# Second attention: scores made twice, maxima folded into the queries, four heads at a time

## The edit

The second attention becomes one pass over 16 groups of four heads, eight of each batch element. Queries and keys are written with 32 columns a head: 16 of data, then zeros for queries and ones for keys. So four heads fill 128 rows once transposed, in plain float32, with no stacks. The scores are made twice. The first ones (queries as rows) serve only for the maxima: one VectorE operation masks a strip, writes it back over itself in PSUM and stores the negated maximum in column 16 of the query's head. That tile of queries is transposed a second time (`turn(g.q1, p, "m_turned")`), ScalarE copies it out of PSUM, and the second scores come out with keys as rows and the maximum already taken off, since row 16 of the keys is one. ScalarE takes the exponential of two heads at a time, and GpSimd sets the part above the diagonal to zero. Nothing is transposed between the exponentials and the values. The first scores of the next four are issued ahead of the second transposition. Six banks hold both kinds of scores in turn; one bank serves all transpositions, one the output. In the projections the scratch tiles move to other places, the weights have a ring of 12 slots where there were 4, and GpSimd fills the padding; the last stage reads its attention result from `g.y`.

```diff
+        rows = GateRows(nc, ctx, g, "rows1", g.gate0, (1,), g.bank[6:8],
+                        out=g.q1[:, 0:1, :].rearrange("p n (b d) -> p n b d", b=B))
+        norm = Norm(nc, ctx, g, "n2", 1, 0, gate=rows, xn=g.y, hf=g.v1[:, :, :, :].rearrange("p t h w -> p (t h w)")
+                    [:, 0:NT * D].rearrange("p (k n) -> p k n", k=KT))
         w = [sb(f"w_{p}", [P, 3, KT, D], F32R) for p in ("hi", "lo")]
         chunks = Weights(nc, ctx, g, "p1", [(weights[c * KT + k], w[0][:, c, k, :], w[1][:, c, k, :])
+                                            for c in range(3) for k in range(KT)], 3 * KT,
+                         raw=g.k1[:, 0:6, :].rearrange("p t (a n) -> p (t a) n", n=512))
         trig = sb("trig", [P, 2, 2, TT])
...
+        by_cos, by_sin = g.y[:, 0:2, :], g.y[:, 2:4, :]
...
+            for x, one in ((g.q1, 0.0), (g.k1, 1.0)):
+                rest = x[:, :, :].rearrange("p t (h s) -> p (t h) s", s=PAD)[:, :, HD1:]
+                pool.memset(rest, one).then_inc(s_["padded"], 1)
...
-def layer1_attention(nc, g, b):
+def layer1_attention(nc, g):
...
+        sem = lambda n: g.sem(f"a1_{n}")
+        HG = P // PAD
+        PER_B = H1 // HG
+        FOURS = B * PER_B
+        S_PARTS = ((0, 1), (2,), (3,))
+        T_PARTS = ((0,), (1, 3), (2,))
+        S_COL = (0, P, 0, 0)
+        T_COL = (0, 0, 0, 3 * P)
+        P_COL = (0, T, 2 * T, T + 3 * P)
+        T_WIDE = (T, T, 2 * P)
+        P_PART = (0, T, 2 * T)
+        q_t = sb("q_t", [P, 2, T])
+        q_m = sb("q_m", [P, 2, T])
+        k_t = sb("k_t", [P, 3, T])
+        probs = sb("probs", [P, 2, HG, 2 * T + 2 * P])
...
+        FIRST_BANK = {("S", 0): 0, ("T", 0): 4, ("S", 1): 2, ("T", 1): 0, ("S", 2): 4, ("T", 2): 2}
...
+            def turn(src, n, name):
+                for t in range(TT):
+                    mm = pe.transpose(turn_bank[:, t * P:(t + 1) * P], src[:, tile(n, t), columns(n)], g.ident[:, :])
+                mm.then_inc(s_[name], 1)
...
+            def emptied(kind, n, part):
+                for half in range(2):
+                    if before[kind, n, part, half]:
+                        pe.wait_ge(*consumed(*before[kind, n, part, half]))
+            def score(n, part):
+                if part == 0:
+                    pe.wait_ge(s_["q_taken"], n + 1)
+                    pe.wait_ge(s_["k_taken"], n + 1)
+                emptied("S", n, part)
+                for u in S_PARTS[part]:
+                    for i in range(HG):
+                        mm = pe.matmul(g.wide[:, bank("S", part, i), S_COL[u]:S_COL[u] + (u + 1) * P],
+                                       q_t[rows(i, HD1), n % 2, u * P:(u + 1) * P],
+                                       k_t[rows(i, HD1), n % 3, 0:(u + 1) * P], start=True, stop=True)
                 mm.then_inc(s_["scores"], 1)
+            def flipped(n, part):
+                if part == 0:
+                    pe.wait_ge(s_["m_taken"], n + 1)
+                emptied("T", n, part)
+                for j in T_PARTS[part]:
+                    for i in range(HG):
+                        mm = pe.matmul(g.wide[:, bank("T", part, i), T_COL[j]:T_COL[j] + T - j * P],
+                                       k_t[rows(i, HD1 + 1), n % 3, j * P:(j + 1) * P],
+                                       q_m[rows(i, HD1 + 1), n % 2, j * P:], start=True, stop=True)
+                mm.then_inc(s_["flipped"], 1)
+            def values(n, j, last):
+                if j == 0 and n:
+                    pe.wait_ge(s_["out_t"], n)
+                pe.wait_ge(s_["chosen"], n * TT + (0, 1, 3, 2)[j] + 1)
                 for i in range(HG):
+                    mm = pe.matmul(out_bank[rows(i, VW), j * P:], g.v1[:, tile(n, j), n % PER_B * HG + i, :],
+                                   probs[:, n % 2, i, P_COL[j]:P_COL[j] + T - j * P], start=(j == 0), stop=last)
+                if last:
                     mm.then_inc(s_["pv"], 1)
...
+            for p in range(-2, FOURS + 1):
+                here, nxt, after, old = 0 <= p < FOURS, 0 <= p + 1 < FOURS, p + 2 < FOURS, 0 <= p - 1
+                if nxt:
+                    score(p + 1, 0)
+                if here:
+                    pe.wait_ge(s_["maxed"], max_count["S", p, 2, 1])
+                    bank_left(p - 1, min(p + 2, FOURS), min(p + 2, FOURS), 0)
+                    turn(g.q1, p, "m_turned")
+                    flipped(p, 0)
+                if old:
+                    values(p - 1, 2, True)
+                if nxt:
+                    score(p + 1, 1)
+                if here:
+                    flipped(p, 1)
+                if old:
+                    bank_left(p - 1, 0, min(p + 2, FOURS), min(p + 1, FOURS))
+                    back(p - 1)
+                if here:
+                    values(p, 0, False)
+                if after:
+                    bank_left(p, 0, p + 2, p + 1)
+                    turn(g.q1, p + 2, "q_turned")
+                if nxt:
+                    score(p + 1, 2)
+                if here:
+                    flipped(p, 2)
+                    values(p, 1, False)
+                    values(p, 3, False)
+                if after:
+                    bank_left(0, p + 3, 0, 0)
+                    turn(g.k1, p + 2, "k_turned")
         @block.scalar
         def _(act):
+            def exponential(n, part):
+                if part == 0 and n >= 2:
+                    act.wait_ge(s_["pv"], n - 1)
+                act.wait_ge(s_["flipped"], n * len(T_PARTS) + part + 1)
+                for half in range(2):
+                    a = bank("T", part, 2 * half)
+                    act.activation(probs[:, n % 2, 2 * half:2 * half + 2, P_PART[part]:P_PART[part] + T_WIDE[part]],
+                                   g.wide[:, a:a + 2, 0:T_WIDE[part]], ACT.Exp).then_inc(s_["exped"], 1)
...
+            def take_m(n):
+                act.wait_ge(s_["m_turned"], n + 1)
+                if n >= 2:
+                    act.wait_ge(s_["flipped"], (n - 1) * len(T_PARTS))
+                act.activation(q_m[:, n % 2, :], turn_bank[:, :], ACT.Copy).then_inc(s_["m_taken"], 1)
...
+            for p in range(-2, FOURS + 1):
+                here, after, old = 0 <= p < FOURS, p + 2 < FOURS, 0 <= p - 1
+                if here:
+                    take_m(p)
+                    exponential(p, 0)
+                if old:
+                    take_out(p - 1)
+                if here:
+                    exponential(p, 1)
+                if after:
+                    take_q(p + 2)
+                if here:
+                    exponential(p, 2)
+                if after:
+                    take_k(p + 2)
         @block.vector
         def _(dve):
+            def maxima(n, part):
+                dve.wait_ge(s_["scores"], n * len(S_PARTS) + part + 1)
+                for half in range(2):
+                    for i in (2 * half, 2 * half + 1):
+                        for u in S_PARTS[part]:
+                            w = (u + 1) * P
+                            at = (n % PER_B * HG + i) * PAD + HD1
+                            unmasked = g.wide[:, bank("S", part, i), S_COL[u]:S_COL[u] + w]
+                            dve.tensor_tensor_reduce(out=unmasked, in0=unmasked, in1=g.shade[:, TT * P - w:], scale=-1.0,
+                                                     scalar=-NEG, op0=ALU.add, op1=ALU.min,
+                                                     accum_out=g.q1[:, tile(n, u), at:at + 1])\
+                               .then_inc(s_["maxed"], 1)
...
+            for p in range(-2, FOURS + 1):
+                nxt, old = 0 <= p + 1 < FOURS, 0 <= p - 1
+                if nxt:
+                    maxima(p + 1, 0)
+                    maxima(p + 1, 1)
+                if old:
+                    finish(p - 1)
+                if nxt:
+                    maxima(p + 1, 2)
+        @block.gpsimd
+        def _(pool):
+            for n in range(FOURS):
+                for c, j in enumerate((0, 1, 3, 2)):
+                    part = (0, 1, 2, 1)[j]
+                    pool.wait_ge(s_["exped"], (n * len(T_PARTS) + part + 1) * 2)
+                    diagonal = probs[:, n % 2, :, P_COL[j]:P_COL[j] + P]
+                    pool.affine_select(out=diagonal, in_=diagonal, compare_op=ALU.is_ge, fill=0.0, base=0,
+                                       pattern=[[0, HG], [1, P]], channel_multiplier=-1).then_inc(s_["chosen"], 1)
...
-        g.q1 = sb("q1", [P, NT, D])
-        g.v1 = sb("v1", [P, NT, H1, VW])
-        g.k1 = g.y
+        g.q1, g.k1 = (sb(n, [P, NT, H1 * PAD]) for n in ("q1", "k1"))
+        values = ctx.enter_context(ExitStack())
+        g.v1 = values.enter_context(nc.sbuf_tensor("v1", [P, NT, H1, VW], F32))
         part = ctx.enter_context(ExitStack())
         operands(part, "attention1")
         layer1_projections(nc, g, a["l1_chunks"], a["rope1"])
         part.close()
-        for b in range(B):
-            layer1_attention(nc, g, b)
+        layer1_attention(nc, g)
+        values.close()
```

(167 more changed lines are left out.)

73 lines of the change are left out of this document (17 added, 56 removed).

## The computation

```python
h = _layernorm(x, axis=-1) * (1 + ca) + sa
...
xq = (x @ wq.T).reshape(B, T, n_heads, hd)   # n_heads 32, hd 16
xk = (x @ wk.T).reshape(B, T, n_heads, hd)
xv = (x @ wv.T).reshape(B, T, n_heads, hd)
xq = rotary_pos_emb(xq)
xk = rotary_pos_emb(xk)
scores = jnp.einsum('bqhd,bkhd->bhqk', xq, xk) * scale
scores = jnp.where(causal[None, None], scores, NEG_INF)
probs = jax.nn.softmax(scores.astype(jnp.float32), axis=-1).astype(xq.dtype)
out = jnp.einsum('bhqk,bkhd->bqhd', probs, xv).reshape(B, T, C)
return out @ wo.T
```

## Where the time went without the edit

| | |
|---|---|
| time, median of 3 | 1845.21 us |
| the profiled execution's own time | 1844.38 us |
| its span in the profile | 1842.6 us |
| TensorE matmuls busy | 1596.8 us (87%) |
| TensorE weight loads busy | 1227.6 us (67%) |
| VectorE busy | 1093.5 us (59%) |
| ScalarE busy | 892.8 us (48%) |
| GpSimd busy | 490.8 us (27%) |
| mean granted TensorE clock | 0.939 |

### Profiler output for the unedited kernel

How to read it: one execution, slowest core, us unless ns; L and a number is a source line. 1 busy time by engine, 2 the same in 40 slices (tenths; PEclk the granted TensorE clock), 3 DMA queues, 4 the chain that set the end, 5 groups by cost and what they waited for, 6 DMA issues and landing times. The chain is left out here.

```text
span 1842.6 us, 24696 instructions
## 1 busy us (share of the span) xinstructions
PE 1596.8 (87%) x8344; PEld 1227.6 (67%) x8344; DVE 1093.5 (59%) x2287; ACT 892.8 (48%) x1940; POOL 490.8 (27%) x407
## 2 busy tenths in 40 slices
PE   6799999999999999987479999996697887788858
PEld 1587788878877887775348888855575445444647
DVE  5566666666666666664644545446527666666344
ACT  2476667666766666664212222211416555555141
POOL 0653425343434334230212213112630000000350
PEclk9899999999999999999569999998798999899879
DMA  5210101010101001000122212200100000000011
GB/s 186 88 44 9 47 1 49 15 41 12 41 24 35 18 12 41 1 1 1 47 70 63 91 51 74 80 17 23 46 1 1 1 1 1 1 1 1 23 63 46
DMA packets 34704, 63.16 MB, mean 34 GB/s; under 512 B 4621, under 2 KB 4621, under 8 KB 34595
## 3 DMA queue, kind: packets, MB, share of 16 engines
q1 hardware_dynamic: 33875, 61.70, 10.8%
q10 hardware_dynamic: 720, 0.06, 0.0%
HBM read 59.64 MB, written 2.11 MB: 34 GB/s over the span
## 5 line engine op out<-in xcount | busy, mean ns | idle before, releaser
L544 POOL TENSOR_TENSOR a_turned<-a_by_cos,a_by_sin 128x512 f32<-128x512 f32 x80 | 103.1, 1289 | 406.4 <-DVE a_by_sin L726 406.4
L684 ACT ACTIVATE a_probs<-a_probs,a_negmax 128x128 f32<-128x128 f32 (+3 forms) x256 | 143.1, 559 | 126.3 <-DVE a_negmax L743 125.1
L1428 ACT ACTIVATE a_stack_probs<-banks,a_negmax 128x128 f32<-128x128 f32 (+3 forms) x256 | 120.8, 524 | 114.6 <-DVE a_negmax L1480 114.0
L743 DVE CUSTOM_DVE_ANT_0 a_probs<-banks,shade 128x128 f32<-128x128 f32 (+3 forms) x256 | 124.5, 486 | 72.9 <-PE banks L96 69.4
L1347 PE MATMUL banks<-ident,a_stack_probs 128*128 128x128 f32 x640 | 105.4, 292 | 50.7 <-ACT a_stack_probs L1428 25.0
L692 ACT ACTIVATE a_probs<-a_probs,a_rsum 128x128 f32<-128x128 f32 (+3 forms) x256 | 140.8, 550 | 0.0
L1480 DVE TENSOR_REDUCE a_negmax<-banks 128x2 f32<-128x256 f32 (+3 forms) x128 | 105.2, 822 | 60.0 <-PE banks L1336 58.9
L936 POOL TENSOR_TENSOR e_w_lo<-e_raw,e_w_hi 128x512 fp32r<-128x512 f32 x54 | 72.2, 1357 | 248.7 <-ACT e_w_hi L930 248.7
L759 DVE TENSOR_TENSOR a_pt_lo<-banks,a_pt_hi 128x512 fp32r<-128x512 f32 x160 | 105.3, 682 | 33.8 <-ACT a_pt_hi L699 32.8
L726 DVE TENSOR_TENSOR a_by_sin<-a_plain,a_table 64x512 f32<-64x512 f32 x160 | 119.2, 745 | 2.2
L94 PE MATMUL banks<-a_wo_hi,a_o_hi 128*128 128x512 f32 x256 | 107.1, 418 | 15.0 <-issue 15.0
(11 more groups left out here) (264 smaller groups left out, 4306.8 us busy)
## 6 DMA issues: line engine op xcount, KB each, us to landing
a_raw<-in_chunks SPq DMA_DIRECT2D x72, 256.0 KB, 2.7
e_raw<-in_expert_chunks SPq DMA_DIRECT2D x54, 256.0 KB, 2.8
m_wmod<-in_wmod SPq DMA_DIRECT2D x6, 1024.0 KB, 12.9
m_wmod<-in_wmod SPq DMA_DIRECT2D x24, 256.0 KB, 3.7
p_raw<-in_l_chunks SPq DMA_DIRECT2D x12, 256.0 KB, 2.9
x_first<-in_x SPq DMA_DIRECT2D x8, 256.0 KB, 7.2
a_raw<-in_wv_chunks SPq DMA_DIRECT2D x8, 256.0 KB, 2.6
x<-in_x SPq DMA_DIRECT2D x8, 256.0 KB, 4.7
```

Source lines behind the costliest of these rows:

```text
L684: act.activation(p_, p_, ACT.Exp, scale=-1.0, bias=negmax[:, n % ring:n % ring + 1], accum_out=rowsum[:, n % ring:n % ring + 1]).then_inc( ...
L743: dve.tensor_tensor_reduce(out=probs[:, unit % 2, h, 0:w], in0=score_banks[n % 3][:, 0:w], in1=g.shade[:, TT * P - w:], scale=-1.0, scalar ...
L1428: act.activation(probs[:, s % 2 * 2 + i, row[u]:row[u] + (u + 1) * P], score_banks[:, n % 2 * 2 + i, 0:(u + 1) * P], ACT.Exp, bias=negmax[ ...
```

## Measured

Change in run time: +2.2%.

The change made the kernel slower: 1885.76 us (median of 4 executions, 1881.0 to 1891.75) against 1845.93 us, a ratio of 1.0216 (95% interval 1.0185 to 1.0248). The profiled execution took 1891.75 us and has a span of 1890.0 us, 47.4 us more than before. The mean granted clock of TensorE fell from 0.939 to 0.873.

The account below looks back on a forecast made before the run. Three engines at 8 to 10 us each plus some 2.5 us of bank handovers and waits give 12.5 us for four heads, 215 us for the attention with filling and draining; 1845 - 114 is about 1731 us, 8 in 10 between 1695 and 1775.

Parts of the forecast that it names:

- the work taken away: Second attention: both stack stages, one drain, the transpositions of probabilities and their copies go; with the new loop, 114 us saved.
- 9.7 and 8.2 were forecast: Four heads: VectorE 9 us of mask-and-maximum plus about 0.7 to finish; ScalarE 5.8 us of exponentials plus 2.4 of copies.
- 0.7 us for four heads, 512 wide: TensorE, second attention: 512-wide float32 products for four heads at once take about 0.7 us in four groups of columns.
- 12.5 us for four heads: Second attention's loop: three engines with 8 to 10 us each, plus some 2.5 us; 16 of them 200 us.
- TensorE's own work: Second attention, four heads: two sets of scores, the values and 16 transpositions, about 10 us if four row groups overlap.
- waits, put at 2.5 us: Four heads: six banks handed between engines, the wait for the maxima, the second transposition and its copy add some 2.5 us.
- this handing over of banks: Second attention: six banks handed between three engines, counted within the some 2.5 us added for four heads.
- The way that the prediction named for a slower kernel: Row groups don't overlap in float32: TensorE about 20 us for four heads, attention 340 us, kernel 1857 us; slower had chance 0.07.
- Padding and the longer ring of weights: Projections: padding and the longer weight ring change them by about 1 us either way.
- these reads: Second attention, VectorE: an accumulator read of 0.08 us with each of 16 mask-and-maximum operations, within 9 us for four heads.

## Review

### Why the prediction was wrong

The prediction forecast 1731 us, 114 us faster; the kernel took 1885.76 us, 40 us slower than before. What it said of the work taken away holds: VectorE and ScalarE lost 88 and 74 us of busy time in the second attention, and for four heads they took 8.2 and 7.3 us where 9.7 and 8.2 were forecast. The stage still took 369 us where 215 were forecast and 329 had been.

1. **The main cause is TensorE's clock, and the failed step is that matmul times read at a granted clock of 0.93 were carried over to a stage that was then granted 0.59.** The prediction priced the score products by the value products of the kernel before (0.7 us for four heads, 512 wide, which point 3 comes back to) and never asked whether the new ones would keep the clock. With the products contracting over all 32 rows of each head's group in place of 16 or 17, the added rows of the queries being zero, nothing else altered and the same number of matmuls, the clock in the stage rose to 0.90, TensorE's busy time fell from 285 to 194 us and the kernel took 1806.9 us: 79 us less, and 2.0% faster than the kernel before (ratio 0.9799, 0.978 to 0.9819; that kernel took 1843.7 us beside it). So the low products turned a gain of 37 us into a loss of 40. With all rows in the second scores alone it took 1857.9 us at a clock of 0.73, so both kinds of product count.

2. The rival explanation, that short idle gaps in the new order let the clock fall, doesn't hold: with all 32 rows TensorE idled for 32% of the stage, more than the 23% after the change, at the higher clock. Before the change it was idle for 21% at 0.92. The Trainium skill (TensorE: Matmul & The Clock Gate, Part 1) says that the gate is set "based on how busy the PE has been recently". Read as the share of time in which matmuls run, this case's trace disagrees: 77% busy went with 0.59 and 68% with 0.90. Adding full-height matmuls ahead of the transpositions raised the clock too, from 0.60 to 0.74, but cost more than it gave (1905.9 us, one execution).

3. The second failed step is the length of the loop at a good clock, 12.5 us for four heads. With all 32 rows it took 16.9 us, which over 16 groups is 70 us, almost all of the 76 us that this kernel still lies above the forecast. Of the 4.4 us, about 2.1 are TensorE's own work, put at 10 us and measured at 12.1 (194.35 us over 16). Here a reading failed: the 0.7 us for four heads, 512 wide, is half of what the kernel before shows. Its 512-wide values had 40 records in 7.0 us (1460 to 1540 us), and a float32 product has two records, so these are five sets of four heads at 1.4 us. The values of all widths in the second attention before:

```profile
L1359 PE MATMUL banks<-a_pt,v 128*17 128x128 f32 (+3 forms) x512 | 50.9, 480 | 0.0
```

   That is 3.2 us for four heads, and three such sets, two of scores and one of values, would have been put at 9.5 us. With all 32 rows they took 9.8: 3.5 and 3.3 for the scores (56.4 and 52.7 us over 16) and 2.95 for the values. By the halved price they come to an estimated 5.3 us, 0.7 us times the 2.5 that the four widths add up to, times three. That the 10 us was only 2.1 short is in part luck, since the 4.7 us that it then leaves for 16 transpositions was too much: these took 2.9 (46.6 us over 16, some of it beside other products). The other 2.3 are waits, put at 2.5 us and measured at 4.8.

4. Most of these waits are for VectorE to leave banks, 23.7 of 100 us with all 32 rows, or 4.0 us for four heads. Both kinds of scores share six banks, four to a part, so first scores, maxima, second scores and exponentials follow one another and can't overlap more. With the maxima half as wide on top of all 32 rows the kernel took 1784.0 us, 22.9 less, while no other engine was given other work and VectorE had been busy for under half of the time. About three quarters of what the stage lost was idle time of TensorE (20 of 27 us); the rest was a somewhat higher clock, 0.93 in place of 0.90. The prediction named this handing over of banks, but added it as an allowance instead of following one pair of banks through a group. How much a wider set of banks would give wasn't tried.

5. The way that the prediction named for a slower kernel, row groups that don't overlap in float32 and an end at 1857 us, isn't what happened. With all 32 rows a 512-wide set for four heads, eight records, took 1.14 us in all. In the kernel before, 24 float32 products of 512 columns that use all rows took 20.9 us one after another at a clock of 1.00, 0.87 us each, so four would take an estimated 3.5 us, 3.1 times as long. The Trainium skill (TensorE: Matmul & The Clock Gate, Part 3) has matmuls in different row groups running concurrently, 3.07 times faster for four with 512 columns; this trace agrees, with 3.1.

6. Padding and the longer ring of weights were put at 1 us either way. The padding cost about 6 us: two fills of 3.5 us each stand ahead of the rotations in GpSimd's queue, and TensorE idled 7.5 us for want of a free bank where it had idled 1.55. This is read from the traces; no run moved the fills.

### What to carry to other kernels

A matmul's duration is good only at the clock of the stage that it was read in: when a change makes most products use few of the array's rows, look at the granted clock first, and if operands are padded anyway, contract over the zero padding too, which costs no streamed column and here was worth 79 us. Count how many records one product has before its time is read from a group of them. When two engines take turns over the same banks, follow one pair of banks through the loop and add its steps; the busy shares (69, 48 and 42% for TensorE, VectorE and ScalarE here at the good clock) won't show that such a chain sets the pace.

### What the runs showed of the hardware

- TensorE's granted clock in one stage went 0.60, 0.73, 0.93 (steady stretch) as none, one or both kinds of score product used all 32 rows of their groups instead of 16 or 17, though the added rows multiply zeros in the queries by ones in the keys.
- At a mean granted clock of 0.59 a whole group of four heads costs TensorE 17.8 us (284.5 over 16) against 12.1 at 0.90, and the chain is longer by 5.3 us (22.2 against 16.9), so hardly any of it is hidden.
- Few rows do not lengthen a product by themselves: where the upper level was granted, the 512-wide first scores over 16 rows had records of 0.64 us, and so had those over 32 rows (1500 to 1600 us in both kernels). What was lost was lost through the clock.
- A long idle stretch lowered the clock too. In the projections TensorE idled 7.5 us, and the full-height products behind it took 0.63 us each, where after 1.55 us of idle time they took 0.39.
- The read of a mask-and-maximum's accumulator has a record of 0.143 us into the queries' tile, of 0.083 us into the small tile of the first attention. Between two such operations it costs VectorE nothing that the profile shows, since the next one starts together with it and outlasts it:

```profile
1521.65 0.47 DVE L1485 CUSTOM_DVE_ANT_0 banks<-banks,shade 128x256 f32<-128x256 f32 x1
1522.04 0.14 DVE L1485 DVE_READ_ACCUMULATOR2_ANT q<- 128x1 f32 x1
1522.04 0.33 DVE L1485 CUSTOM_DVE_ANT_0 banks<-banks,shade 128x128 f32<-128x128 f32 x1
```

  The prediction had added these reads to VectorE's sum. Why the record is longer wasn't tried.
